# Node phases cut into two-block chunks beside the groups of the edge loops of a four-layer graph network

## The diff under test

The node stages are rewritten as steps on chunks of two blocks (23 chunks, 46 blocks); the last three blocks go to new stages rest0, rest1, rest2. Each edge loop runs 3 laps plain; for the other 23 laps it has two bodies, chosen at run time by a flag: in one, each engine does one step of a chunk beside each group of the lap; in the other the laps are plain, and new stages again0, again1, again2 do the same steps in a loop afterwards, under the opposite condition. The flag is computed in edge_lists (for layer 0 combined with a bound on the spread of the scores). The third layer's edge loop no longer computes its exponentials a second time: edges2v sums them into NUM, one number an edge, and table2 has one column for the reciprocal sums, written by a new stage store_sums. take_maxima and finish become one stage in parts of four blocks.

```diff
+FIRST = 3
+CHUNKS = LAPS - FIRST
+LEFT = CHUNKS * 2
...
@@ edge_lists; order and order_i have the shape [TG, GP] @@
+                    g.iota(order_i[:], [[1, GP]], base=1, channel_multiplier=GP)
...
-                    g.partition_all_reduce(SC[:, 4:6], SC[:, 2:4], P, RMAX).then_inc(red_out, 1)
+                    g.partition_all_reduce(SC[:, 5:8], SC[:, 2:5], P, RMAX).then_inc(red_out, 1)
...
+                    v.memset(SC[:, 4:5], -1.0)
+                    ch.step(v.tensor_scalar(order_i[:], order_i[:], 2, None, ALU.logical_shift_right))
+                    ch.step(v.tensor_copy(order[:], order_i[:]))
+                    ch.step(v.tensor_scalar(order[:], order[:], float(2 * P), -4.0 * P, ALU.mult, ALU.add))
...
                     ch.step(v.tensor_scalar(gmin[:], gmin[:], float(NP - W), None, ALU.min))
                     dve.sem_inc(base_ready, 1)
+                    ch.step(v.tensor_tensor(order[:], order[:], gmin[:], ALU.subtract))
+                    ch.step(v.tensor_reduce(SC[0:TG, 4:5], order[:], AXX, ALU.max))
...
+                    v.tensor_scalar(SC[:, 8:9], SC[:, 5:6], float(W), None, ALU.is_ge)
+                    ch.step(v.tensor_scalar(SC[:, 6:8], SC[:, 6:8], 0.0, None, ALU.is_gt))
+                    ch.step(v.tensor_tensor(SC[:, 7:8], SC[:, 7:8], SC[:, 8:9], ALU.max))
+                    v.tensor_copy(FLAG[:, 4:5], SC[:, 7:8])
...
@@ table0 @@
+                    ch.step(v.tensor_copy(FLAG[:, 5:6], SC[:, 2:3]))
+                    ch.step(v.tensor_tensor(FLAG[:, 5:6], FLAG[:, 5:6], FLAG[:, 4:5], ALU.max))
...
+        def in_order(eng, col):
+            return eng.value_load(FLAG[0:1, col:col + 1], min_val=0, max_val=1) < 1
+        def out_of_order(eng, col):
+            return eng.value_load(FLAG[0:1, col:col + 1], min_val=0, max_val=1) > 0
...
@@ edges1, ScalarE (edges0 and edges2 alike, and so the other engines) @@
+                        with act.Fori(0, FIRST) as turn:
+                            for b in range(RING):
+                                act_group(act, pss, turn, b)
+                        with act.If(in_order(act, 4)):
+                            with act.Fori(FIRST, LAPS) as turn:
+                                n, blk = chunk_of(turn)
+                                act.wait_ge(acc_chain, number(pss, turn, 0) + 1)
+                                copy_sums(act, S, n, blk, 2, False)
+                                act_group(act, pss, turn, 0)
+                                root(act, S, n * 2 + 1, 2)
+                                root(act, S, n * 2 + 2, 2)
+                                act_group(act, pss, turn, 1)
+                                write_rows(act, S, n, blk, 2, XB, True)
+                                act_group(act, pss, turn, 2)
+                                copy_turned(act, S, n, 2)
+                                act_group(act, pss, turn, 3)
+                        with act.If(out_of_order(act, 4)):
+                            with act.Fori(FIRST, LAPS) as turn:
+                                for b in range(RING):
+                                    act_group(act, pss, turn, b)
...
@@ again2 (again0 and again1 alike) @@
+                    with act.If(out_of_order(act, 4)):
+                        start_acts(act, S)
+                        with act.Fori(0, CHUNKS) as n:
+                            copy_sums(act, S, n, n * 2, 2, False)
+                            root(act, S, n + 1, 2)
+                            write_rows(act, S, n, n * 2, 2, X, False)
+                            copy_turned(act, S, n, 2)
...
+                    with pe.If(out_of_order(pe, 4)):
+                        start_pe(pe, S)
+                        with pe.Fori(0, CHUNKS) as n:
+                            turn_sums(pe, S, n, 2, False)
+                            turn_rows(pe, S, n, 2)
+                            relations(pe, S, n, 2)
...
+                    with dve.If(out_of_order(dve, 4)):
+                        start_dve(dve, S)
+                        dve.sem_inc(S.kept, 1)
+                        with dve.Fori(0, CHUNKS) as n:
+                            mix_weighted(dve, S, n, n * 2, 2)
+                            scales(dve, S, n + 1, n, 2)
+                            keep_relations(dve, S, n, n * 2, 2)
...
+        def mix_weighted(dve, S, n, blk, nb):
+            ch = Chain(dve, S.chain, n * 3)
+            dve.wait_ge(S.turned, n + 2)
+            dve.wait_ge(S.rows_ready, n + 1)
+            ch.step(v.scalar_tensor_tensor(rows(NYS, nb), rows(PS[5], nb), 0.0, XB[:, ds(blk, nb), :], ALU.max, ALU.add))
+            dve.sem_inc(S.taken, 1)
+            statistics(ch, nb)
+            dve.sem_inc(S.root_in, 1)
...
@@ edges2, VectorE, in place of the second computation of the scores and exponentials @@
+                    cg.step(v.tensor_tensor(WEP[:, q], NUM[:, ds(k8, U)], G[:, b, :, D], ALU.mult))
+                    v.tensor_tensor(SEL[:, q], SEL[:, q], per(WEP[:, q], W), ALU.mult).then_inc(sel_ready, 1)
...
@@ edges2v_near, VectorE, each group @@
+                                    dve.wait_ge(w_ready, i + 1)
+                                    v.tensor_tensor(NUM[:, ds(k, U)], NUM[:, ds(k, U)], WE[:, 1 - q, :, 0], ALU.add)
...
-        for stage in (edge_lists, table0, exact0, edges0, close0, open1, edges1, close1, open2, exact2, edges2v_wide,
-                      edges2v_near, table2, edges2, close2, open3, edges3, take_maxima, exact3, finish):
+        for stage in (edge_lists, table0, exact0, edges0, again0, rest0, edges1, again1, rest1, exact2, edges2v_wide,
+                      edges2v_near, store_sums, edges2, again2, rest2, edges3, exact3, finish):
```

More of the change, by code:

```diff
@@ new lines, in turn_sums @@
+        def turn_sums(pe, S, n, nb, with_den):
+            pe.wait_ge(S.sums_ready, n + 1)
+            pe.wait_ge(S.taken, n + 1)
+            for j in range(nb):
+                last = t.transpose(PS[5][:, j * P:(j + 1) * P], NSA[:, j * P:(j + 1) * P], IDENT[:])
+                if with_den:
+                    last = t.transpose(PS[5][:, 3 * P + j * 16:3 * P + j * 16 + DR], NSD[:, j * P:(j + 1) * P],
+                                       IDENT[0:DR, 0:DR])
+            last.then_inc(S.turned, 1)
@@ new lines, in statistics, with root @@
+        def statistics(ch, nb):
+            pass_wait(ch.eng)
+            for j in range(nb):
+                ins = v.bn_stats(BN6[:, 0, j, :], NYS[:, j * P:(j + 1) * P])
+            ch.step(ins)
+            pass_wait(ch.eng)
+            for j in range(nb):
+                ins = v.bn_aggr(SM[:, 0, j, 4:6], BN6[:, 0, j, :])
+            ch.step(ins)
+        def root(act, S, count, nb):
+            act.wait_ge(S.root_in, count)
+            a.activation(SM[:, 0, 0:nb, 2], SM[:, 0, 0:nb, 5], ACT.Sqrt, bias=EPS[:]).then_inc(S.root_out, 1)
@@ new lines, in scales, with write_rows @@
+        def scales(dve, S, count, n, nb):
+            dve.wait_ge(S.root_out, count)
+            v.reciprocal(SM[:, 0, 0:nb, 2], SM[:, 0, 0:nb, 2]).then_inc(S.inverted, 1)
+            dve.wait_ge(S.inverted, count)
+            v.scalar_tensor_tensor(SM[:, 0, 0:nb, 3], SM[:, 0, 0:nb, 4], -1.0, SM[:, 0, 0:nb, 2], ALU.mult,
+                                   ALU.mult).then_inc(S.scaled, 1)
+        def write_rows(act, S, n, blk, nb, to, stored):
+            act.wait_ge(S.scaled, n + 1)
+            act.wait_ge(S.rows_turned, n + 1)
+            if stored:
+                act.wait_ge(S.stored, n * 16 + 16)
+            for j in range(nb):
+                ins = a.activation(NSX[:, j * P:(j + 1) * P], NYS[:, j * P:(j + 1) * P], ACT.Identity,
+                                   bias=SM[:, 0, j, 3:4], scale=SM[:, 0, j, 2:3])
+            ins.then_inc(S.rows_ready, 1)
+            act.wait_ge(S.rows_ready, n + 2)
+            a.copy(to[:, ds(blk, nb), :], rows(NSX, nb))
@@ new lines, in turn_rows, with copy_turned @@
+        def turn_rows(pe, S, n, nb):
+            pe.wait_ge(S.rows_ready, n + 2)
+            pe.wait_ge(S.copied, n + 1)
+            for j in range(nb):
+                last = t.transpose(PS[6][:, j * P:(j + 1) * P], NSX[:, j * P:(j + 1) * P], IDENT[:])
+            last.then_inc(S.rows_turned, 1)
+        def copy_turned(act, S, n, nb):
+            act.wait_ge(S.rows_turned, n + 2)
+            act.wait_ge(S.multiplied, n + 1)
+            a.copy(NST[:, 0:nb * P], PS[6][:, 0:nb * P]).then_inc(S.copied, 1)
@@ new lines, in store_rows1, with self_term @@
+        def store_rows1(act, S, blk, nb):
+            act.dma_start(T1.rearrange("(b p) f -> p b f", p=P)[:, ds(blk, nb), :], rows(NSX, nb)).then_inc(S.stored, 16)
+        def self_term(pe, S, n, nb):
+            pe.wait_ge(S.copied, n + 2)
+            pe.wait_ge(S.kept, n + 1)
+            for j in range(nb):
+                last = t.matmul(PS[7][:, j * P:(j + 1) * P], NST[:, j * P:(j + 1) * P], NW[:, D:2 * D],
+                                start=True, stop=True)
+            last.then_inc(S.multiplied, 1)
```

(187 more changed lines are left out.)

1411 lines of the change are left out of this document (686 added, 725 removed).

## What the kernel has to compute

```python
x = _layernorm(x + gat(x))        # 4 heads; softmax over the edges of a target, 1e-16 guard
x = _layernorm(x + sage(x))       # mean of x[src] @ W_msg.T, plus x @ W_self.T + b, relu, layernorm
x = _layernorm(x + attention(x))  # softmax over the edges of a SOURCE, weighted sum at the target, relu
x = _layernorm(x + relations(x))  # max over edges of x[src] @ weight[rel] + bias[rel], plus x @ weight[-1] + bias[-1]
```

## Baseline

| what | before |
|---|---|
| time, median of 3 runs | 6726.24 us (6715.46 to 6746.5) |
| the profiled execution's own time | 6715.16 us |
| its span | 6713.3 us |
| PE busy | 2628.7 us (39%) |
| PEld busy | 2378.4 us (35%) |
| DVE busy | 2083.6 us (31%) |
| ACT busy | 563.4 us (8%) |
| POOL busy | 3368.4 us (50%) |
| mean granted TensorE clock | 0.626 of full speed |

### Profiler output for the unedited kernel

How to read it: one execution, slowest core, us unless ns; L and a number is a source line. 1 busy time by engine, 2 the same in 40 slices (tenths; PEclk the granted TensorE clock), 3 DMA queues, 4 the chain that set the end, 5 groups by cost and what they waited for, 6 DMA issues and landing times. The chain is left out here.

```text
span 6713.3 us, 64028 instructions
## 1 busy us (share of the span) xinstructions
PE 2628.7 (39%) x16227; PEld 2378.4 (35%) x16227; DVE 2083.6 (31%) x5384; ACT 563.4 (8%) x1463; POOL 3368.4 (50%) x3551
## 2 busy tenths in 40 slices
PE   2343333335433322323999433333336522232220
PEld 2333333333322222222999433333333322222220
DVE  3333333335111110144666422222232122222223
ACT  1000000001000000000222100000000011110110
POOL 2555555550566666620222366666650266666652
PEclk9999999965555555555555555555555556555665
DMA  3222222221111111102222222222221244443441
GB/s 81 57 55 57 55 55 55 55 55 34 41 47 45 46 45 46 47 17 17 83 85 84 70 62 61 62 62 61 62 54 46 62 113 112 114 116 106 114 116 37
DMA packets 412469, 435.39 MB, mean 65 GB/s; under 512 B 131660, under 2 KB 300961, under 8 KB 412273
## 3 DMA queue, kind: packets, MB, share of 16 engines
q0 software_dynamic: 108064, 224.09, 14.0%
q1 hardware_dynamic: 304374, 210.99, 11.6%
HBM read 351.93 MB, written 84.13 MB: 65 GB/s over the span
## 5 line engine op out<-in xcount | busy, mean ns | idle before, releaser
L480 POOL DMA_INDIRECT G<-table,IC x3328 | 3158.0, 949 | 1934.8 <-issue 1038.8
L1426 PE MATMUL PS<-SEL,G 128*128 128x96 f32 x1664 | 387.1, 427 | 813.8 <-DVE SEL L1469 782.4
L666 PE MATMUL PS<-SEL,GW 128*128 128x96 f32 x1664 | 414.1, 411 | 721.2 <-issue 592.6
L789 PE MATMUL PS<-SEL,G 128*128 128x96 f32 x1664 | 365.1, 413 | 832.0 <-DVE SEL L513 460.4
L1426 PEld LDWEIGHTS PS<-SEL,G 128*128 128x128 f32 x1664 | 362.7, 330 | 821.9 <-DVE SEL L1469 534.7
L666 PEld LDWEIGHTS PS<-SEL,GW 128*128 128x128 f32 x1664 | 381.0, 322 | 760.6 <-issue 618.2
L789 PEld LDWEIGHTS PS<-SEL,G 128*128 128x128 f32 x1664 | 347.3, 319 | 849.8 <-DVE SEL L513 487.7
L1583 DVE TENSOR_TENSOR_SCAN GW<-BIG,GW,PS 128x512 f32<-128x512 bf16 x208 | 266.2, 1280 | 954.5 <-DMA BIG<-run_mask 616.5
L528 DVE TENSOR_TENSOR BIG<-BIG,PS 128x96 f32 x315 | 79.4, 252 | 1527.2 <-remote 1303.4
L1545 PE MATMUL PS<-IDENT,GW 128*128 128x128 f32 x840 | 191.5, 403 | 859.6 <-DVEq L1587 439.3
L1545 PEld LDWEIGHTS PS<-IDENT,GW 128*128 128x128 f32 x840 | 156.2, 212 | 886.8 <-DVEq L1587 451.6
(11 more groups left out here) (302 smaller groups left out, 3365.7 us busy)
## 6 DMA issues: line engine op xcount, KB each, us to landing
ROWS<-edge_places SPq DMA_DIRECT2D x314, 192.0 KB
running_max<-BIG SPq DMA_DIRECT2D x105, 512.0 KB
G<-table,IC POOLq DMA_INDIRECT x3328
G<-source_in_block SPq DMA_DIRECT2D x105, 256.0 KB
BIG<-run_mask SPq DMA_DIRECT2D x104, 256.0 KB
table<-BIG SPq DMA_DIRECT2D x28, 256.0 KB
table<-BIG SPq DMA_DIRECT2D x28, 192.0 KB, 2.3
WIN<-target_terms SPq DMA_DIRECT2D x209, 0.6 KB, 2.1
```

The costliest lines, as they stand in the source:

```text
L480: pool.indirect_dma_start(out=G[:, b, u, 0:width], out_offset=None, in_=table, in_offset=bass.IndirectOffsetOnAxis(ap=IC[:, b * U + u:b * ...
L666: t.matmul(PS[q][:, 0:W], GW[:, q, u, :], SEL[:, q, u, :], start=u == 0, stop=u == U - 1)
L789: last = t.matmul(PS[q][:, 0:W], G[:, b, u, 0:D], SEL[:, q, u, :], start=u == 0, stop=u == U - 1)
L1426: last = t.matmul(PS[q][:, 0:W], G[:, b, u, 0:D], SEL[:, q, u, :], start=u == 0, stop=u == U - 1)
```

## Expected

GpSimd's gathers pace the edge loops, with node work run serially behind them: 1080 against 720 us (+360), less about 95 and 35 given back, plus 15 for sums, net about +240, so 6960 us, range 6820 to 7120.

## Measured

Slower: a run takes 0.87% more time than it did.

The changed kernel takes 6793.05 us (median of 10 runs, 6777.93 to 6808.33), the kernel before on the same occasions 6736.41 us (10 runs, 6715.46 to 6750.79). The ratio is 1.0087, with a 95% interval of 1.0072 to 1.0103: slower by 0.9%, some 57 us. The profiled execution took 6806.16 us with a span of 6803.7 us, against 6713.3 us of span before, so the two traces differ by 90 us, more than the medians: the profiled execution before was as fast as the fastest of its runs, the one after nearly as slow as the slowest of its own.

A forecast was written before the change was run, and what follows sets the result against it.

The forecast's parts named there:

- the guard never lets the node steps into the loops: Guard of the edge loops: padding slots 104 to 111 give 480, above 0, so both flags are 1 and loops run plain.
- 13, 15 and 14 us a chunk: Node work in again0, again1, again2: estimated time per chunk of two blocks, 23 times 42 or about 970 us.
- All the work between the loops: Node phases with ends and barriers near 720 us before; chunks, three tails, guards and column store about 1080 after: +360.
- the net of about +240: Whole kernel: +360 between loops, less about 95 at the end and 35 in layer 2, with 15 for sums.
- relation matmuls at 1.14 us a record: Node chunks behind the loops: price of each relation matmul record, used with VectorE steps of 684 ns per 512 elements.
- the overlap that the prediction named: End of the kernel: take_maxima and finish overlap, giving back about 95 of 180 us.
- Layer 2's shorter group: Layer 2's edge loop: its shorter group gives back about 35 us.
- The sums kept in the exponential pass: Exponential pass: keeping the sums there costs 15 us.
- The way to the other side: Edge loops: the flags do allow the interleaving, some 650 us leave, time about 6020 us; faster was given 0.12.
- nearly free: Node phases, standing alone between loops before, would cost almost nothing inside the edge loops; no size given for the cost.
- GpSimd's gathers pace all four edge loops: Four edge loops: eight gathers a group at 949 ns, about 0.3 us between them, some 10 us a group.

## Looking back

### Why the prediction was right in kind and wrong in size

**The main cause: the guard never lets the node steps into the loops.** The changed kernel decides at run time whether a node chunk may run beside the groups of an edge loop, by comparing the nodes that a lap will need with the smallest target of each group. It compares all 112 slots, and the last 8 hold only padding, whose smallest target was clipped to 6176 just before while the expected count goes on to 6656. The flag is therefore set for any edge list, and the node work runs behind each loop. The trace shows it (no copy of a chunk's sums between 1827.89 and 3041.75 us, where the second loop runs), and one line settles it: with the expected count clipped to 6176 as well, the kernel took 6094.85 us, 0.901 of the time before (interval 0.8992 to 0.9028), in place of 6793.05. The prediction stated this from the code alone and gave a slower kernel a chance of 0.86; that step was right.

**What the waiting work costs.** Behind the loops the chunks took 11.85, 13.0 and 10.25 us each, 23 of each, with one buffer and each step waiting for another engine. The stretches between loops grew from 180 to 297 us after layer 0 and from 250 to 360 after layer 1, and fell from 284 to 267 after layer 2, where matmuls of a row of ones that added a bias are gone (38.8 us of TensorE's busy time before; no run takes that share apart from the other changes of the stage). The stages before had taken 3 or 4 blocks a step in two buffers.

**The step that failed: "13, 15 and 14 us a chunk".** The prediction put a chunk behind layers 0, 1 and 2 at these times, 23 times 42 or about 970 us. They took 11.85, 13.0 and 10.25, so 23 times the sum is 807 us: 163 us too much. All the work between the loops was to grow from 720 to 1080 us, by 360; by the traces it grew from 753 to 943, by 190. These 170 us, less some 15 us that were to be given back and were not, are the gap between the net of about +240 and the 89 us that the two traces differ by. The largest miss was layer 2, 3.75 us a chunk. The prediction priced "relation matmuls at 1.14 us a record", the mean busy time of one, and records overlap. TensorE's timeline of the kernel after, the relations of one chunk, and below it those of one block in the kernel before:

```profile
5309.08 2.07 PE L876 MATMUL PS<-BIG 128*128 128x512 f32 x2 [0.46 <-ACT BIG L738]
5310.95 0.63 PE L877 MATMUL PS<-BIG 128*128 128x128 f32 x2
5311.37 1.61 PE L876 MATMUL PS<-BIG 128*128 128x512 f32 x2
5312.82 0.39 PE L877 MATMUL PS<-BIG 128*128 128x128 f32 x2
```

```profile
5149.40 2.08 PE L2118 MATMUL PS<-GW,G 128*128 128x512 f32 x2
5151.26 0.63 PE L2119 MATMUL PS<-GW,G 128*128 128x128 f32 x2
```

Eight records take 4.1 us (5309.08 to 5313.21); four at 1140 ns and four at 421 ns, the means in the trace before, would be 6.2 us end to end. A part of that is the clock: the granted mean was 0.50 from 5309 to 5311 and 0.66 from 5311 to 5313.3, and the second pair of long records took 1.61 us where the first took 2.07. But at 0.50 the two long and two short records of one block already stood in 2.5 us of the timeline before (5149.40 to 5151.89), 5.0 for two blocks. So overlap is some 1.2 us and the clock some 0.9 us of the 3.75. The matmuls of layer 0's self term are alike: four records with a mean of 460 ns stand in 1.22 us of the timeline after (1574.93 to 1576.15), not 1.84, and that is 0.6 of layer 0's 1.15 us. In these rows a chain pays the distance between starts and one tail. The Trainium skill's page "TensorE: Matmul & The Clock Gate", section "Back-to-back issue gap", says of the gap between matmuls that it "is what matters for sustained throughput"; these rows agree, 1.22 us for four. The rest of the miss, with all of layer 1's 2.0 us a chunk, can't be put down to a step, since the prediction gave no sum for a single chunk; that cause stays open.

**What was given back.** The end of the kernel won 80 us (177 to 97) where 95 were forecast. Making VectorE wait for all gathers of the running maxima before its first part brought it to 121 us, so some 24 us are the overlap that the prediction named, and 56 come from shorter work behind the gathers (46 us on VectorE in place of 88, and rows stored part by part), which it did not name. That the total came near the forecast is luck in part. Layer 2's shorter group won 25 us of the forecast 35 in this trace, and 36 to 39 us in the two other traces that run the same loop: its 1218 us are now close to the 1198 of layer 1's loop, where VectorE is busy for half as long. The sums kept in the exponential pass were to cost 15 us and cost nothing: that stretch is 571 us in both traces, although VectorE is busy 446.53 us in it in place of 391.88, while TensorE is busy for 565 of the 571 us in both.

**The result against the range.** 6793.05 us is 27 us below the lower end of 6820. The direction and the mechanism were forecast; the size of the net was taken almost three times too high by the traces (240 against 89), and four times by the medians (57). The price of the chunks alone, 163 us too high, takes 6960 us to 6797, 4 us from the result; the other misses nearly cancel, which is luck.

**The way to the other side** was priced at 6020 us if the flags let the node steps into the loops; with the guard opened it was 6094.85. The steps, called "nearly free" there, are so only roughly: the three loops grew by 30, 50 and 19 us over plain ones, 99 us against some 800 saved between the loops. Behind these words stood the reading that GpSimd's gathers pace all four edge loops. They do so in part only: 832 gathers at 1.25 us from start to start are 1040 us, and from the first gather to the last the loops take 1184 to 1382 us in the two traces. The rest is in part GpSimd's wait for ScalarE's copy of a group's indices, and this wait grew with the node steps in the loops, from 337 to 387 us in the first loop, 142 to 197 in the second and 171 to 183 in the third: about as much as the loops grew.

### What to carry to other kernels

Evaluate a run-time guard by hand on the padded tail before pricing what it protects: a test over all slots must treat padding as the data path does, and a fallback that gives the same answer hides that it always runs. A fallback of small serial chunks is priced by the chain of one chunk, with matmuls at the distance of their starts and not at the mean of their records. Work moved into a loop that waits for gathers was cheap here, not free: 99 us of growth for 816 us less between the loops.

### What the runs showed of the hardware that was not expected

- ScalarE's table loads don't stand only where a function needs them: the loops behind layers 0 and 2 (again0 and again2) show two loads of 1283 ns a chunk (with the tails, 48 ahead of the sums' copy and 48 ahead of the root), and the loop behind layer 1 runs the same copies and roots with none. Of the loads in these loops only those ahead of the copy behind layer 0 cost time, 1.25 us each: with the square root left out no loads were left, those chunks took 10.6 us in place of 11.85, and the others took what they had. The Trainium skill's page "ScalarE activation tables: per-element evaluation and per-set limits", section "What a function is on this engine", puts two functions of different sets one load of 1283 ns apart; the trace agrees, 1283 ns.
- At the end of the kernel VectorE's steps stood up to 7.25 us apart, most of them while the gathers of the running maxima ran beside them, 26 us of idle time in all, and followed without such gaps when it waited for all gathers first. The cause is open.
- The first edge loop ran at a mean granted clock of 0.94 of full speed in the trace before and 0.56 in the trace after, and took 1415 us in both: TensorE doesn't pace it. Outside that loop the mean lies between 0.50, which is the lower of its two levels (1.2 GHz), and 0.66 in every stretch of both traces.
